# A four-layer graph network: attention messages on ScalarE, later scatter and rescaling, and another order of the look-up comparisons

### What does this kernel compute?

```python
# first layer
msg = silu(relu(x[src] + silu(edge_attr_64 @ We + be)) @ Wm + bm);  agg = segment_sum(msg, dst)
# attention
e = leaky_relu(s_i[dst] + s_j[src], 0.01)
ex = exp(e - segment_max(e, dst)[dst])
out = relu(segment_sum(ex / segment_sum(ex, dst)[dst] * x[src], dst))
# propagation: degree-scaled segment_sum of x[src]
# last layer
msg = relu(x[src] + edge_attr_16 @ W_e + b_e);  agg = segment_sum(msg, dst)
```

### What does the change do?

The first and last layers run `search_next` (at the round's last step this is the next keys and their first comparisons) directly behind `search`, ahead of `add`. In the attention layer the messages are formed on ScalarE, chunk by chunk, at the end of its step; the scatter, the rescaling and the addition each run one group later; `fac` gets two buffers. The ends of the loops are drained to match.

```diff
@@ setup @@
-        LAGS = (1, 3)
+        LAGS = (1, 4)
@@ Windows.__init__ @@
-                self.lag, self.count = lag, RING if lag == 1 else RING + 1
+                self.lag, self.count = lag, RING if lag == 1 else RING + lag - 2
@@ first layer and last layer, DVE step (the same edit in both) @@
                             if ahead(i):
                                 lookup.search(dve, i + 1, 2 * r + 1)
+                            if ahead(i):
+                                lookup.search_next(dve, i, r)
                             if r == 0:
                                 windows.load(i)
                             if not (isinstance(n, int) and n == 0):
                                 add(n - 1, r)
-                            if ahead(i):
-                                lookup.search_next(dve, i, r)
@@ attention, tiles @@
-            fac = sb("fac", [D + 1, W], f32, ls)
+            fac = sb("fac", [D + 1, 2, W], f32, ls)
@@ attention, PE step @@
-                            if reached(n, 2):
-                                scatter(n - 2, (r - 2) % RING)
+                            if reached(n, 3):
+                                scatter(n - 3, (r - 3) % RING)
@@ attention, ACT @@
-                        def exps(n):
+                        def exps(n, r):
+                            q = r % 2
                             act.wait_ge(S["factor_in"], n + 1)
-                            need(act, S["scaled"], n)
-                            nc.scalar.activation(fac[:, :], drop[:, :], ACT.Exp).then_inc(S["factor_done"], 1)
+                            need(act, S["scaled"], n - 1)
+                            nc.scalar.activation(fac[:, q, :], drop[:, :], ACT.Exp).then_inc(S["factor_done"], 1)
                             act.wait_ge(S["exp_in"], n + 1)
                             need(act, S["msg_done"], n)
                             nc.scalar.activation(ex[:, :], ec[:, :], ACT.Exp).then_inc(S["exp_done"], 1)
+                            act.wait_ge(S["exp_done"], n + 1)
+                            need(act, S["scattered"], n - 1)
+                            nc.scalar.copy(msg[:, q, :, D], ex[:, :])
+                            for c in range(C):
+                                last = nc.scalar.activation(msg[:, q, c, 0:D], kept[:, r, c, 0:D], ACT.Copy, scale=ex[:, c:c + 1])
+                            last.then_inc(S["msg_done"], 1)
...
                             keep_rows(i, r)
-                            if reached(n, 2):
-                                exps(n - 2)
...
                             last.then_inc(S["hot_kept"], 1)
+                            if reached(n, 2):
+                                exps(n - 2, (r - 2) % RING)
@@ attention, DVE @@
-                        def messages(n, r, at):
+                        def rescale(n, q, at):
...
-                            nc.vector.tensor_tensor(node_sum[0:D + 1, at], node_sum[0:D + 1, at], fac[:, :],
+                            nc.vector.tensor_tensor(node_sum[0:D + 1, at], node_sum[0:D + 1, at], fac[:, q, :],
                                                     ALU.mult).then_inc(S["scaled"], 1)
-                            dve.wait_ge(S["exp_done"], n + 1)
-                            need(dve, S["scattered"], n - 1)
-                            nc.vector.tensor_copy(msg[:, r % 2, :, D], ex[:, :])
-                            nc.vector.tensor_tensor(msg[:, r % 2, :, 0:D], kept[:, r, :, 0:D], ex[:, :].unsqueeze(2).to_broadcast([P, C, D]),
-                                                    ALU.mult).then_inc(S["msg_done"], 1)
@@ attention, DVE step @@
                             if reached(n, 1):
                                 maxima(n - 1)
+                            if reached(n, 4):
+                                add(n - 4, windows.of(r, 4))
                             if reached(n, 3):
-                                add(n - 3, windows.of(r, 3))
+                                rescale(n - 3, (r - 3) % 2, windows.of(r, 3))
                             if reached(n, 2):
                                 exponents(n - 2, (r - 2) % RING)
-                                messages(n - 2, (r - 2) % RING, windows.of(r, 2))
```

More of the change, by code:

```diff
@@ L1074, in tail @@
                             spread_max(G - 1)
+                            scatter(G - 3, (G - 3) % RING)
+                            look_up(G - 1, 1)
                             scatter(G - 2, (G - 2) % RING)
-                            look_up(G - 1, 1)
                             scatter(G - 1, (G - 1) % RING)
@@ L1113, in step @@
                             last.then_inc(S["hot_kept"], 1)
+                            if reached(n, 2):
+                                exps(n - 2, (r - 2) % RING)
                         def tail():
-                            exps(G - 2)
-                            exps(G - 1)
+                            exps(G - 2, (G - 2) % RING)
+                            exps(G - 1, (G - 1) % RING)
                         over_groups(act, step, tail)
@@ L1121, in _ @@
                     def _(dve):
-                        windows = Windows(3)
+                        windows = Windows(4)
                         show_iota(dve, in_window)
@@ L1199, in step @@
                                 maxima(n - 1)
+                            if reached(n, 4):
+                                add(n - 4, windows.of(r, 4))
                             if reached(n, 3):
-                                add(n - 3, windows.of(r, 3))
+                                rescale(n - 3, (r - 3) % 2, windows.of(r, 3))
                             if reached(n, 2):
                                 exponents(n - 2, (r - 2) % RING)
-                                messages(n - 2, (r - 2) % RING, windows.of(r, 2))
                         def tail():
-                            add(G - 3, windows.of(0, 3))
                             scores(G - 2, windows.of(0, 2))
                             maxima(G - 1)
+                            add(G - 4, windows.of(0, 4))
+                            rescale(G - 3, (G - 3) % 2, windows.of(0, 3))
                             exponents(G - 2, (G - 2) % RING)
-                            messages(G - 2, (G - 2) % RING, windows.of(0, 2))
-                            add(G - 2, windows.of(1, 3))
                             scores(G - 1, windows.of(1, 2))
+                            add(G - 3, windows.of(1, 4))
+                            rescale(G - 2, (G - 2) % 2, windows.of(1, 3))
                             exponents(G - 1, (G - 1) % RING)
-                            messages(G - 1, (G - 1) % RING, windows.of(1, 2))
-                            add(G - 1, windows.of(2, 3))
+                            add(G - 2, windows.of(2, 4))
+                            rescale(G - 1, (G - 1) % 2, windows.of(2, 3))
+                            add(G - 1, windows.of(3, 4))
                         nc.vector.tensor_tensor(rows[:, 0], xn[:, :, :], over_tiles(vec["w_i"][:, :]), ALU.mult).then_inc(S["si_prod"], 1)
```

### What does the profiler show before the change?

One profiled execution on the slowest core, in us unless ns is written; L12 is line 12 of the kernel. 1 busy time (PEld: TensorE's weight loads), 2 busy tenths in 40 slices (PEclk: granted clock), 3 DMA queues, 4 the chain that ended last, 5 costly groups with the idle time before them and its releaser, 6 DMA issues. The chain is left out here.

```text
span 7076.7 us, 161998 instructions
## 1 busy us (share of the span) xinstructions
PE 5771.4 (82%) x53590; PEld 4897.1 (69%) x53590; DVE 4472.4 (63%) x14253; ACT 2858.1 (40%) x7312; POOL 4511.6 (64%) x5026
## 2 busy tenths in 40 slices
PE   5888898889836666666666659999969999999996
PEld 4777777777736666666666647665558888888885
DVE  6555555555555555555555589987766666666666
ACT  4777767777723333333333336666500000000000
POOL 5777777777747777777777712222147776777673
PEclk8999999999966667766666679999979999999997
DMA  2222222222221111111111100000011111111111
GB/s 63 61 60 60 60 56 58 57 60 56 53 40 26 26 26 26 26 26 26 26 26 26 26 3 1 1 0 1 0 37 44 43 40 42 42 42 42 42 40 29
DMA packets 313540, 250.99 MB, mean 35 GB/s; under 512 B 181215, under 2 KB 207920, under 8 KB 313136
## 3 DMA queue, kind: packets, MB, share of 16 engines
q0 software_dynamic: 135168, 139.49, 11.1%
q1 hardware_dynamic: 178292, 110.49, 5.9%
HBM read 244.77 MB, written 4.86 MB: 35 GB/s over the span
## 5 line engine op out<-in xcount | busy, mean ns | idle before, releaser
L504 POOL DMA_INDIRECT xg<-table,idx x2848 | 2858.8, 1004 | 1090.2 <-issue 896.4
L504 POOL DMA_INDIRECT xg<-in_x,idx x1376 | 1402.6, 1019 | 475.0 <-issue 392.0
L625 PEld LDWEIGHTS wide<-split,match 128*128 128x128 bf16 x14112 | 1188.9, 101 | 607.9 <-DVE xg L644 325.0
L625 PE MATMUL wide<-split,match 128*128 128x192 bf16 x14112 | 1359.1, 253 | 301.3 <-DVE xg L644 247.4
L605 DVE TENSOR_SCALAR match<-tile_key 128x512 bf16<-128x512 bf16 (+1 forms) x4716 | 1272.7, 335 | 25.6 <-DVE tile_key L595 22.0
L1047 PE MATMUL bank<-hot,msg 128*65 128x80 f32 x3136 | 469.7, 343 | 638.6 <-DVE msg L1171 638.6
L625 PE MATMUL bank<-split,match 128*128 128x192 bf16 x9408 | 938.3, 252 | 0.0
L1047 PEld LDWEIGHTS bank<-hot,msg 128*65 128x65 f32 x3136 | 423.2, 229 | 668.1 <-DVE msg L1171 668.1
L625 PEld LDWEIGHTS bank<-split,match 128*128 128x128 bf16 x9408 | 821.9, 101 | 4.8
L1545 ACT ACTIVATE msg<-msg 128x512 f32<-128x512 f32 x196 | 123.4, 630 | 1672.5 <-DVE msg L1582 1672.5
L1344 ACT CAST counts<-bank 128x400 bf16<-128x400 f32 (+3 forms) x784 | 595.2, 763 | 384.5 <-PE bank L1299 383.4
(11 more groups left out here) (266 smaller groups left out, 8652.1 us busy)
## 6 DMA issues: line engine op xcount, KB each, us to landing
attr<-in_edge_attr SPq DMA_DIRECT2D x196, 256.0 KB
xg<-table,idx POOLq DMA_INDIRECT x2848
xg<-in_x,idx POOLq DMA_INDIRECT x1376
src_b<-in_src_looked_up SPq DMA_DIRECT2D x49, 384.0 KB
src_b<-in_src_looked_up SPq DMA_DIRECT2D x49, 256.0 KB
attr<-in_edge_attr SPq DMA_DIRECT2D x196, 64.0 KB
idx<-in_src SPq DMA_DIRECT2D x588, 4.0 KB
si_all<-si_row SPq DMA_DIRECT2D x1, 3136.0 KB, 11.4
```

Of the source, the lines that this page charges most:

```text
L504: nc.gpsimd.indirect_dma_start(xg[:, r, c, 0:D + (layer == 1)], None, table[layer][:, :], bass.IndirectOffsetOnAxis(ap=idx[:, r, c:c + 1], ...
L625: last = nc.tensor.matmul(self.at[c], self.match[:, j % 2, t - PIECES[j][0], c * P:(c + 1) * P], self.split[:, t].rearrange("p k d -> p (k ...
```

### How fast was the old version?

| what | value |
|---|---|
| time, median of 3 | 7095.3 us (7089.22 to 7096.09) |
| the profiled execution's own time | 7078.48 us |
| its span | 7076.7 us |
| mean granted TensorE clock | 0.865 |
| PE / PEld busy | 5771.4 (82%) / 4897.1 (69%) us |
| DVE busy | 4472.4 us (63%) |
| ACT busy | 2858.1 us (40%) |
| POOL busy | 4511.6 us (64%) |

### What did the forecast say?

The prediction took POOL's gathers to set the pace in the attention and first layers, and PE to be nearly full in the last. It summed 7095 - 80 - 65 - 45 = 6905 us, range 6825 to 7010.

### Faster or slower?

New time over old: 0.9477, so faster.

The changed kernel takes 6722.9 us, median of four (6721.7 to 6723.9), against 7095.05 us of the kernel before in the same comparison: a ratio of 0.9477, 95% interval 0.9461 to 0.9493.

The account below looks back on a forecast made before the run.

Parts of the forecast that it names:

- The attention term: Attention layer: one gather per group, held by DVE's message multiplication, drops from 1.35 to 0.94 us; 0.41 x 196 = 80 us.
- The last layer's term: Last layer: earlier comparisons shorten PE's wait for the choice of looked-up rows; 1.3 us in 49 rounds, 65 us.
- its one wait is for the choice, 50.9 us: Last layer: nearly full PE waits only for the choice of looked-up rows, 24.6 rounds at 2.1 us each.
- The first layer's term: First layer: earlier comparisons take most of POOL's 74 us wait for PE's transposes; 45 us counted.
- the joined comparisons would hold gathers longer: First layer: two runs of comparisons standing together may hold gathers longer; 45 us counted of the 74 us wait.
- The named way to a slower kernel: First layer: one long comparison run holds a gather, 1.6 us more per group, 314 us, ending at 7264 us; slower 0.04.
- POOL sets the pace of the first layer and TensorE fills the last: First layer: POOL sets the pace, waiting 47.4 us of 1200 for transposes; last layer: PE is nearly full.

### Why the direction was right and the gain twice as large

The main cause of the 5.2% is the place of the comparisons on DVE. Of the 356.7 us between the profiled spans, 276.3 us (129.5 in the first layer, 146.8 in the last) came with the comparisons put ahead of the addition, and 81.4 us with the attention messages on ScalarE. Before, DVE's addition waited for TensorE's scatter, with the next keys and comparisons queued behind it, and behind those the choice, DVE's sum of the looked-up parts into the rows; TensorE in turn waited for the choice once in each round of both layers, 247.4 us in 94 rounds. After, it waits in none.

- **The attention term was right.** The forecast read that one gather in each group was held by the message multiplication on DVE and counted 0.41 us x 196 = 80 us; the layer became 81.4 us shorter. With the messages put back on DVE and the longer lags kept, 61.8 us were lost again, and gathers ended 0.82 us after the multiplication as before. That the extra work fits into ACT's idle time was right too: ACT still waits 3.7 us for each group's rows. In the Trainium skill, "SBUF — State Buffer", section "Who interferes with whom", a DVE instruction with two SBUF inputs contends with a GpSimd instruction that reads SBUF, through a shared read interface. The trace agrees in the outcome: this multiplication of two SBUF tiles held a gather in 190 of 196 groups; what the two contended for stands in no row.

- **The last layer's term, 65 us for 146.8, was mis-sized.** The forecast took the wait of TensorE for the choice of looked-up rows, 2.1 us a round, and counted 1.3 us of it. Two things were wrong. The wait went away altogether: a round's first step, over the 47 full rounds, fell from 11.55 us on average to 8.19, as long as the two steps behind it. And the wait cost more than its idle time. In the kernel before, 14 rounds had a first step of about 10.38 us, 2.2 us over the 8.19 us of after, and 33 rounds one of about 12.03 us; in each of those 33 the granted clock lay at 0.5 for 3.4 us behind the idle stretch, 1.2 instead of 2.4 GHz, and in none of the 14. So the idle time is 47 x 2.19 = 103 us and the clock 33 x 1.65 = 54 us, 157 us together by this count; about 10 of them were lost again at the layer's end, where the last message comes 14.7 us behind TensorE's last edge-attribute matmuls instead of 3.4. With TensorE kept busy through the wait by 24 useless matmuls, the half-clock time of this layer fell from 139 to 22 us and no first step took 12 us any more. The step that failed is "its one wait is for the choice, 50.9 us", priced at 1.3 us a round with no reason given for leaving out the rest, and with the clock behind the wait put at nothing: slow matmuls stand in the busy column. The Trainium skill describes the pattern in "TensorE: Matmul & The Clock Gate", section "HAM oscillation — how this bites in real kernels": matmuls that follow a wait of TensorE start at half the clock, and this is paid at each turn of the loop. The waits of its example are longer than the 2.1 us here; this trace agrees in 33 rounds of 47 and not in the other 14.

- **The first layer's term, 45 us for 129.5, was mis-sized because gathers were held less, and not longer.** The forecast put the gathers' wait for the transposes at 74 us and counted 45 us, since two runs of comparisons in one might hold gathers longer. That wait went nearly whole (74.4 to 2.1 us), but 0.30 us of each of its 82 pieces is the pause between two gathers that stays: the idle time between gathers fell by 50.4 us. The step that failed is that the joined comparisons would hold gathers longer and take back a part of the gain: the gathers' busy time fell by 63.4 us (1402.6 to 1339.2) instead of growing, and those of more than 1.6 us went from 81 to 2. Another 15.4 us came at the layer's end, where the last transposes follow the last gather's start after 3.5 us instead of 18.9. 50.4 + 63.4 + 15.4 = 129.2 us is nearly all of the 129.5. The waits for the transposes came from TensorE's wait for the choice, 3.2 us a round, which the forecast did not see in this layer: with the comparisons put ahead only at a round's last step TensorE's wait and the gathers' went away, and 52 gathers were still held; with them put ahead only in the other three steps TensorE waited 154.6 us as before, and only 2 were. The named way to a slower kernel, a gather held through one long run, exists all the same: with the comparisons put ahead only at a round's last step, one gather in about half the last layer's rounds was held for 3.3 us. In the whole edit it did not occur.

- **That POOL sets the pace of the first layer and TensorE fills the last was right.** After the change TensorE is busy in all of an 800 us stretch of the last layer (5700 to 6500 us), and the first layer's gathers follow each other with 0.30 us between them and hardly a wait.

- **The two halves of the edit need each other in the last layer.** With the comparisons put ahead only at the last step of a round, the layer gained 57.9 us, with them ahead only in the other three steps 26.2 us, with both 146.8 us. In the first case held gathers brought the rows late, and the choice, which stands behind the message on DVE, came late with them; in the second the choice still stood behind comparisons and keys, TensorE waited as long as before (96.3 against 95.6 us), and the gain is that of 16 fewer rounds with the half clock.

What stays open: why only some of the waits of TensorE were followed by the half clock, and what makes a run of comparisons let a gather through in one place (1.02 us instead of 0.94 in the two shown) and hold it to the run's end in another. In the kernel after, gathers pass inside runs of twelve; in the kernel before, some were held by runs of six of the same instruction. No run here tells what decides either, so a gain of this kind can't yet be forecast from the order alone.

### What carries over to other kernels?

Work that only looks ahead belongs before an engine's wait, not behind it; check what else stands behind that wait in the engine's list, and who waits for it. Price a wait of TensorE by the length of the whole step with and without it, at the granted clock of the matmuls behind it, and not by the idle column. And where gathers issued by POOL set the pace, look at each one that is longer than the rest for a DVE instruction that ends a fixed time before it does.

### What did the hardware show that was not expected?

A gather's end follows the DVE instruction that holds it at a nearly fixed distance: 0.81 to 0.83 us behind the attention multiplications of the kernel before (190 of them), 0.81 us behind the run of comparisons shown, 0.82 us behind the key step. A whole row of DVE instructions can hold one gather, 3.29 us through the rest of a run of comparisons and two key steps, and the same kind of row can let gathers through at 1.02 us. Idle stretches of about 2 us on TensorE were followed by the half clock in 33 rounds of 47 and by the full clock in 14, and the stretches were as long in both (medians 2.02 us).
